# Last two softmax tiles moved to the first short phase, output weights loaded in halves, statistics behind the routing of block one, and another order of the first stage

## The diff under test

- First stage: SyncE loads both context halves and the first two units first, then x; later x tiles come from ScalarE's queue, and SyncE stores keys and values between its unit loads. ScalarE splits a unit one step earlier, the statistics of x tile 0 stand behind the context split, and the reciprocal of tile i stands behind the low part of unit i (of unit 1 for tile 0).
- Heads: `prod` is one tile used twice, `masked` is two, so that both last tiles can wait masked.
- Phase 0: of the softmax only tile 5's last part is left. Exponentials, sums and splits of tiles 6 and 7 move to the start of phase 1, their stores to its pair 10; waits for all stores stand ahead of phase 2.
- Output weights are loaded in two halves, each as soon as its own buffer half is free.
- Feed-forward: in `slot(1)` VectorE's statistics of block 2 stand behind the routing of block 1.

The diff without most of its context:

```diff
@@ -63,6 +63,7 @@
     XB = 3
+    KEYS_AT, VALUES_AT = 6, HKV + 6
     with ExitStack() as ctx:
@@ -139,23 +140,33 @@
-    def load_x(i):
-        wait(sp, xn_ready, i - XB + 1)
-        sp.dma_start(x_in[:, i % XB], a["x"][i * P:(i + 1) * P, :]).then_inc(x_in_sem[i % XB], 16)
+    def store_keys(gp):
+        sp.wait_ge(k_roped, gp + 1)
+        for c in range(2):
+            sp.dma_start(scratch["keys"][c, gp * P:(gp + 1) * P, :], k_rot[:, 2 * c, :]).then_inc(k_stored, 16)
...
+    def store_values(g):
+        sp.wait_ge(v_lo_ready, g + 1)
+        for c, part in enumerate((v_hi, v_lo)):
+            sp.dma_start(scratch["values"][c, g], part[:, g % 2].bitcast(F32)).then_inc(v_stored[g % 2], 16)
...
         sp.dma_start(ctx_raw[:, half(h)], src).then_inc(ctx_in[h], 16)
-        if h == 0:
-            load_unit(0)
-            load_x(0)
-    load_unit(1)
-    load_x(1)
-    load_x(2)
+        load_unit(h)
+    for i in range(XB):
+        sp.dma_start(x_in[:, i], a["x"][i * P:(i + 1) * P, :]).then_inc(x_in_sem[i], 16)
     for n in range(2, UNITS):
         load_unit(n)
-        if n + 1 < NLN:
-            load_x(n + 1)
+        if n >= KEYS_AT and n % 2 == 0 and (n - KEYS_AT) // 2 < GP:
+            store_keys((n - KEYS_AT) // 2)
+        if n >= VALUES_AT:
+            store_values(n - VALUES_AT)
+    for g in range(UNITS - VALUES_AT, HKV):
+        store_values(g)
+    sp.wait_ge(k_stored, 32 * GP)
+    for i in range(2):
+        sp.wait_ge(v_stored[i], 32 * HKV // 2)
@@ -195,6 +206,10 @@
+    def load_x(i):
+        act.wait_ge(xn_ready, i - XB + 1)
+        act.dma_start(x_in[:, i % XB], a["x"][i * P:(i + 1) * P, :]).then_inc(x_in_sem[i % XB], 16)
@@ -212,16 +227,6 @@
-    def store_keys(gp):
-        act.wait_ge(k_roped, gp + 1)
-        for c in range(2):
-            act.dma_start(scratch["keys"][c, gp * P:(gp + 1) * P, :], k_rot[:, 2 * c, :]).then_inc(k_stored, 16)
...
-    def store_values(g):
-        act.wait_ge(v_lo_ready, g + 1)
-        for c, part in enumerate((v_hi, v_lo)):
-            act.dma_start(scratch["values"][c, g], part[:, g % 2].bitcast(F32)).then_inc(v_stored[g % 2], 16)
@@ -229,23 +234,19 @@
         nc.scalar.copy(ctx_hi[:, half(h)], ctx_raw[:, half(h)]).then_inc(ctx_hi_ready, 1)
+        if h == 0:
+            split_unit(0)
     for n in range(NU + 2):
-        split_unit(n)
+        if n + 1 < UNITS:
+            split_unit(n + 1)
         if n < NLN:
             normalise(n)
+        if n + XB < NLN:
+            load_x(n + XB)
         if HKV <= n - 1 < NU:
...
-        if 0 <= n - 2 < HKV and (n - 2) % 2 == 1:
-            store_keys((n - 2) // 2)
-        if n - 2 >= HKV:
-            store_values(n - 2 - HKV)
...
-    act.wait_ge(k_stored, 32 * GP)
-    for i in range(2):
-        act.wait_ge(v_stored[i], 32 * HKV // 2)
@@ -262,15 +263,16 @@
     pool.wait_ge(constants_ready, 1)
-    reciprocal_deviation(0)
     for n in range(UNITS):
...
                                     ALU.subtract).then_inc(w_lo_ready, 1)
-        if n + 1 < NLN:
-            reciprocal_deviation(n + 1)
+        if n == 1:
+            reciprocal_deviation(0)
+        if 1 <= n < NLN:
+            reciprocal_deviation(n)
@@ -311,11 +313,11 @@
-    statistics(0)
     for h in range(2):
...
                                 ALU.subtract).then_inc(ctx_lo_ready, 1)
+    statistics(0)
     dve.wait_ge(tables_in, 32)
@@ -369,12 +371,12 @@
     sin_q = sb("sin_q", [P, S])
-    mask = sb("mask", [P, B, S])
-    prod = sb("prod", [P, 2, S])
+    prod = sb("prod", [P, S])
     rot = sb("rot", [P, 2, S])
...
     q_lo = sb("q_lo", [P, 2, S], F32R)
-    masked = sb("masked", [P, S])
+    mask = sb("mask", [P, B, S])
+    masked = sb("masked", [P, 2, S])
     shifted = sb("shifted", [P, NBLK, BLK])
@@ -395,6 +397,12 @@
 p_left = sb("p_left", [P, HP - EARLY_P, 2, S], F32R)
+last_rows = sb("last_rows", [P, NC, HW])
+gate_x = sb("gate_x", [P, 1])
+gate_f = sb("gate_f", [P, 1])
+tanh_x = sb("tanh_x", [P, 1])
+tanh_f = sb("tanh_f", [P, 1])
+sb("gate_edge", [P, 28])
 vt_left = sb("vt_left", [P, 2, HKV, P], F32R)
@@ -516,7 +519,7 @@
 p_in = [sem(f"p_in{i}") for i in range(HP)]
-wo_in = [sem(f"wo_in{i}") for i in range(WO_BUFS)]
+wo_in = [[sem(f"wo_in{i}_{h}") for h in range(2)] for i in range(WO_BUFS)]
 gate_in = sem("gate_x_in")
@@ -597,6 +600,11 @@
+def all_stored(eng):
...
+    for i in range(2):
+        eng.wait_ge(pt_stored[i], 32 * HP * B // 2)
@@ -694,8 +702,9 @@
-        wait(sp, wo_lo_ready, 2 * (k - WO_BUFS) + 2)
-        sp.dma_start(wo_raw[:, k % WO_BUFS], a["wo"][k // HP % NH, k % HP]).then_inc(wo_in[k % WO_BUFS], 16)
+        for h in range(2):
+            wait(sp, wo_lo_ready, 2 * (k - WO_BUFS) + h + 1)
+            sp.dma_start(wo_raw[:, k % WO_BUFS, h], a["wo"][k // HP % NH, k % HP][:, h]).then_inc(wo_in[k % WO_BUFS][h], 16)
@@ -758,25 +767,22 @@
     load_wo(3)
-    sp.wait_ge(masked_ready, HEAD_STEPS)
+    sp.wait_ge(st_done, HEAD_STEPS)
     first_probs(10)
...
     load_wo(5)
-    store_probs(LAST_G, 5)
     first_probs(12)
...
     load_wo(7)
+    store_probs(LAST_G, 5)
     first_probs(14)
     load_wo(8)
-    store_probs(LAST_G, 6)
     first_probs(15)
...
     load_wo(10)
-    store_probs(LAST_G, 7)
-    for i in range(2):
-        sp.wait_ge(pt_stored[i], 32 * HP * B // 2)
+    sp.wait_ge(masked_ready, HEAD_STEPS)
     sp.dma_start(gate_x[:], a["g_xattn"]).then_inc(gate_in, 16)
@@ -785,12 +791,18 @@
         for hp in range(HP):
+            if phase == 0 and hp == P_LAG:
+                sp.wait_ge(pt_stored[1], 32 * (HP * B // 2 - 1))
+            if phase == 1 and hp == 10:
+                store_probs(LAST_G, 6)
+                store_probs(LAST_G, 7)
             if hp in upcoming and rnd * HP + upcoming[hp] < ROUNDS * HP:
...
                 replace_probs(due // HP + 1, due % HP)
-            if phase == 1 and hp == 0:
+            if phase == 2 and hp == 0:
+                all_stored(sp)
                 load_values(1)
@@ -877,6 +889,8 @@
         pe.wait_ge(wo_lo_ready, u + 1)
+        if k == HP + 1 and h == 0:
+            pe.wait_ge(inv_ready, HEAD_STEPS)
         earlier = k - 2 if k >= HP + 2 else k - 1
@@ -1096,15 +1110,8 @@
-        if hp == 0:
-            exponentials(LAST_G, 6)
+        if hp == 1:
             turned_high(LAST_G, 5)
-        elif hp == 2:
-            exponentials(LAST_G, 7)
-        elif hp == 3:
-            turned_high(LAST_G, 6)
-        elif hp == 5:
-            turned_high(LAST_G, 7)
         elif hp == 12:
@@ -1115,7 +1122,7 @@
             act.wait_ge(q_done, 2 * HEAD_STEPS - 1 + k)
-        act.wait_ge(wo_in[k % WO_BUFS], 16 * (k // WO_BUFS + 1))
+        act.wait_ge(wo_in[k % WO_BUFS][h], 16 * (k // WO_BUFS + 1))
         wait(act, vw_done, u - 2 * WO_BUFS + 1)
@@ -1145,6 +1152,7 @@
         if at == 0:
+            all_stored(act)
             load_sign_raw(0)
@@ -1238,6 +1246,11 @@
         for hp in range(HP):
+            if phase == 1 and hp == 0:
+                exponentials(LAST_G, 6)
+                exponentials(LAST_G, 7)
+                turned_high(LAST_G, 6)
+                turned_high(LAST_G, 7)
             if long and hp + 3 < HP:
@@ -1369,15 +1382,14 @@
             split_low(k, h)
-        if k == 3:
+        if k == 4:
             turned_low(LAST_G, 5)
-            over_sums(LAST_G, 6)
-        elif k == 6:
-            turned_low(LAST_G, 6)
-            over_sums(LAST_G, 7)
-        elif k == 8:
-            turned_low(LAST_G, 7)
+        elif k == HP + 1:
+            for j in (6, 7):
+                over_sums(LAST_G, j)
+                turned_low(LAST_G, j)
         elif k == 2 * HP:
+            all_stored(pool)
             nc.gpsimd.memset(minus_one[:], -1.0)
@@ -1416,25 +1428,25 @@
         nc.vector.tensor_tensor(rope_ps[:], q1, cos_q[:], ALU.mult)
-        nc.vector.tensor_tensor(prod[:, 0], q2, sin_q[:], ALU.mult).then_inc(prod_ready, 1)
-        nc.vector.tensor_tensor(prod[:, 1], q1, sin_q[:], ALU.mult)
+        nc.vector.tensor_tensor(prod[:], q2, sin_q[:], ALU.mult).then_inc(prod_ready, 1)
         dve.wait_ge(prod_ready, 2 * u + 1)
         wait(dve, q_lo_ready, 2 * u - 1)
-        nc.vector.tensor_tensor(rot[:, 0], rope_ps[:], prod[:, 0], ALU.subtract).then_inc(rot_ready, 1)
+        nc.vector.tensor_tensor(rot[:, 0], rope_ps[:], prod[:], ALU.subtract).then_inc(rot_ready, 1)
         dve.wait_ge(rot_ready, 2 * u + 1)
+        nc.vector.tensor_tensor(prod[:], q1, sin_q[:], ALU.mult)
         nc.vector.tensor_tensor(rope_ps[:], q2, cos_q[:], ALU.mult).then_inc(prod_ready, 1)
...
         wait(dve, q_lo_ready, 2 * u)
-        nc.vector.tensor_tensor(rot[:, 1], rope_ps[:], prod[:, 1], ALU.add).then_inc(rot_ready, 1)
+        nc.vector.tensor_tensor(rot[:, 1], rope_ps[:], prod[:], ALU.add).then_inc(rot_ready, 1)
...
         dve.wait_ge(st_done, STEPS_G * g + j + 1)
-        nc.vector.tensor_tensor(masked[:], st_ps[:], mask[:, j % B], ALU.add).then_inc(masked_ready, 1)
```

(37 more changed lines are left out.)

## The program it belongs to

```python
def reference(x, ctx, mask, g_xattn, g_ffn, wq, wk, wv, wo, weight, bias, gate_w, in_channel_scale, out_channel_scale):
    # x (4, 512, 1024), ctx (4, 64, 1024); 32 query heads, 8 key/value heads, 128 wide
    h = layernorm(x)
    q = rope(heads(h @ wq)); k = rope(heads(ctx @ wk)); v = heads(ctx @ wv)   # k and v shared by 4 query heads
    attn = softmax(q @ k.T / sqrt(128) + mask)
    x = x + tanh(g_xattn) * (merge(attn @ v) @ wo)
    h = layernorm(x)
    routing = softmax(h @ gate_w.T)                                          # 8 experts
    f = (h * (routing @ in_channel_scale)) @ sign(weight).T * (routing @ out_channel_scale) + bias
    return x + tanh(g_ffn) * f
```

## Where the time went without the edit

| what | value |
|---|---|
| median of three | 1513.62 us (1512.69 to 1514.01) |
| profiled execution | 1511.08 us, span 1509.3 us |
| TensorE busy | 1459.8 us (97%) |
| VectorE, GpSimd, ScalarE busy | 990.7, 718.8, 568.8 us |
| mean granted clock of TensorE | 0.994 |
| chain that ended last | 84% TensorE, 3% issue, 2% GpSimd, 2% DMA |

### Profiler output for the unedited kernel

How to read it: one execution, slowest core, us unless ns; L and a number is a source line. 1 busy time by engine, 2 the same in 40 slices (tenths; PEclk the granted TensorE clock), 3 DMA queues, 4 the chain that set the end, 5 groups by cost and what they waited for, 6 DMA issues and landing times.

```text
span 1509.3 us, 21232 instructions
## 1 busy us (share of the span) xinstructions
PE 1459.8 (97%) x6800; PEld 1205.7 (80%) x6800; DVE 990.7 (66%) x2117; ACT 568.8 (38%) x927; POOL 718.8 (48%) x594
## 2 busy tenths in 40 slices
PE   6989999999999999999999978999999999999998
PEld 5878888888888888888888856887887887878887
DVE  5837788888888887788888885436346246535653
ACT  5732222222222222222222266438348347124542
POOL 5744455554655546545555465325226235025554
PEclk9999999999999999999999999999999999999999
DMA  7830222122221222122211497889989979742321
GB/s 271 292 116 15 80 82 70 50 68 69 76 69 42 76 69 69 56 76 76 69 61 52 102 310 232 271 271 295 328 300 297 338 271 304 259 168 84 112 75 65
DMA packets 105441, 225.99 MB, mean 150 GB/s; under 512 B 11104, under 2 KB 21856, under 8 KB 105248
## 3 DMA queue, kind: packets, MB, share of 16 engines
q1 hardware_dynamic: 99184, 213.30, 43.9%
q10 hardware_dynamic: 6192, 11.86, 2.1%
HBM read 167.45 MB, written 57.67 MB: 149 GB/s over the span
## 4 chain that ended last, share of the span: by engine, by line
PE 84%; issue 3%; POOL 2%; DMA 2%; SPq 1%; DVE 1%; ACT 1%; POOLq 0%; ACTq 0%; DVEq 0%
PE bank L51 19%; PE bank L53 18%; PE bank L52 18%; PE bank L903 7%; PE bank L904 7%; PE bank L905 7%; PE bank L927 5%; DMA w_raw<-in_wo 1%; POOL last_rows L1358 1%; SPq L688 1%; PE bank L942 1%; POOL feed L1350 0%; POOL w_lo L1363 0%; PE bank L951 0%; PE bank L974 0%
## 5 line engine op out<-in xcount | busy, mean ns | idle before, releaser
L51 PE MATMUL bank<-x_hi,w_hi 128*128 128x512 f32 x1024 | 399.9, 391 | 3.9 <-PEq L66 3.9
L52 PE MATMUL bank<-x_lo,w_hi 128*128 128x512 f32 x1024 | 399.6, 390 | 0.0
L53 PE MATMUL bank<-x_hi,w_lo 128*128 128x512 f32 x1024 | 399.6, 390 | 0.0
L1363 POOL TENSOR_TENSOR w_lo<-w_raw,w_hi 128x512 fp32r<-128x512 f32 x128 | 162.4, 1291 | 235.6 <-ACT w_hi L1120 235.6
L1297 POOL TENSOR_TENSOR q_lo<-rot,q_hi 128x512 fp32r<-128x512 f32 x128 | 164.9, 1294 | 185.6 <-ACT q_hi L1061 185.4
L51 PEld LDWEIGHTS bank<-x_hi,w_hi 128*128 128x128 f32 x1024 | 192.9, 188 | 44.2 <-issue 4.1
L52 PEld LDWEIGHTS bank<-x_lo,w_hi 128*128 128x128 f32 x1024 | 193.0, 188 | 40.1
L53 PEld LDWEIGHTS bank<-x_hi,w_lo 128*128 128x128 f32 x1024 | 192.9, 188 | 40.1
L1061 ACT CAST q_hi<-rot 128x512 fp32r<-128x512 f32 x128 | 79.6, 622 | 344.2 <-DVE rot L1423 290.7
L1502 DVE TENSOR_TENSOR project<-bank,project 64x512 fp32r<-64x512 f32 x128 | 87.4, 683 | 166.7 <-ACT project L1128 164.7
L1304 POOL TENSOR_TENSOR pt_lo<-pt,pt_hi 128x512 fp32r<-128x512 f32 x64 | 82.4, 1288 | 144.4 <-ACT pt_hi L1071 144.3
(11 more groups left out here) (141 smaller groups left out, 2632.3 us busy)
## 6 DMA issues: line engine op xcount, KB each, us to landing
project<-probs_scratch SPq DMA_DIRECT2D x160, 256.0 KB, 6.3
w_raw<-in_wo SPq DMA_DIRECT2D x64, 512.0 KB, 5.0
p_left<-probs_scratch SPq DMA_DIRECT2D x96, 256.0 KB, 6.6
w_raw<-in_wq SPq DMA_DIRECT2D x32, 512.0 KB, 5.2
probs_scratch<-pt_hi SPq DMA_DIRECT2D x64, 256.0 KB, 2.6
probs_scratch<-pt_lo SPq DMA_DIRECT2D x64, 256.0 KB, 3.2
x_in<-in_x SPq DMA_DIRECT2D x16, 512.0 KB, 5.4
last_rows<-in_x SPq DMA_DIRECT2D x8, 1024.0 KB, 9.2
```

The costliest lines, as they stand in the source:

```text
L51: pe.matmul(out, hi, rhs_hi, start=first, stop=False, **kw)
L52: pe.matmul(out, hi, rhs_lo, start=False, stop=False, **kw)
L53: return pe.matmul(out, lo, rhs_hi, start=False, stop=last, **kw)
L1363: nc.gpsimd.tensor_tensor(wo_lo[:, i, h], wo_raw[:, i, h], wo_hi[:, i, h].bitcast(F32), ALU.subtract).then_inc(wo_lo_ready, 1)
```

## Forecast, written ahead of the run

The prediction took TensorE to bound the kernel almost everywhere, leaving 49.5 us of idle time and lower-clock stretches to win. Its terms, 4 + 9.5 + 2.5 = 16 us of 1513.6, gave 1498 us, range 1489 to 1507.

## On the chip

Change in run time: -1.5%.

The changed kernel takes 1490.74 us (median of four, 1489.37 to 1491.03) beside 1513.82 us for the kernel before (1512.69 to 1514.33): ratio 0.9847, 95% interval 0.983 to 0.9864, so 23.1 us less where 16 were forecast.

A forecast was written before the change was run, and what follows sets the result against it.

The forecast's parts named there:

- The bound: Almost the whole kernel: TensorE busy 1459.8 of 1509.3 us, so only 49.5 us idle and lower-clock stretches can be won.
- the smaller scratch tile and the doubled masked tile: Where TensorE is never idle: the shorter prod buffer and the doubled masked buffer should be worth nothing.
- First stage, forecast 4 us: First stage: start about 2.5 us earlier and about 1.5 us less waiting in the loop, 4 us.
- The start: First stage: TensorE starts about 2.5 us earlier, without GpSimd's statistics wait and with one x load less ahead.
- The loop: First stage's loop: about 1.5 us less waiting, since ScalarE no longer holds the stores.
- First long phase, forecast 9.5 us: From 860 to 980, TensorE idle 14.4 us: late output weights and the last tile's softmax leave; 9.5 us won.
- the halves: First long phase: output weights loaded in halves shorten their wait by 1 to 2 us, counted as 1.5.
- the forecast's other terms: First long phase: 4.5 us idle between 930 and 940, 1 us of clock, 2.5 us of waits between splits.
- Nothing comes back: Short phase: moved softmax fits into roughly 19 us (48 matmuls of 0.39 us) before the next value product, costing nothing.
- Last stage, forecast 2.5 us: From 1355 to 1365, idle 2.5 us, clock 0.83: routing first removes most of both; 2.5 us, part may return.
- The way to the other side: Store waits hold first-stage weight loads, moved softmax holds short-phase value products: over 18 us, 1517 us; slower 0.04.
- The forecast's three terms: First stage 4 us, first long phase 9.5 us, final part 2.5 us: 16 us.

## Looking back

### Why the kernel became faster, and by more than forecast

The main cause is that two stretches in which TensorE stood or ran at the lower clock were emptied: the first long phase became 11.8 us shorter (77.5 to 65.7) and the first stage 10.1 us shorter (89.16 to 79.02 until the first query matmul). With the softmax of the last two tiles put back alone, the first long phase took 77.2 us again; with the whole old first stage put back alone, the first query came at 87.4 us. The last stage gave 4.8 us, and phases 2 to 7 took 7.0 us back, 5.4 of them in phase 2.

1. *The bound.* The forecast said that only TensorE's idle time and its time at the lower clock can be won. That held: its busy time fell by 3.9 us and its idle time by 16.3 us (1509.3 less 1459.8, against 1489.1 less 1455.9), together the 20.2 us. The query stage, where the forecast expected nothing of the smaller scratch tile and the doubled masked tile, changed by 0.4 us.

2. *First stage, forecast 4 us, measured 10.1. This term was mis-sized, in both its parts.* (The old stage took 89.2 us in one profile and 87.4 in another, so the gain is 8.4 to 10.1 us.) The start came 5.0 us earlier and not 2.5. The forecast counted the statistics and reciprocal ahead of the first low part of the weights, but not that ScalarE had to split both context halves before the first weights; the first products need only one half, and with the split between the halves TensorE began at 8.97, while the second was still being split. The loop gave 5.1 us and not 1.5: up to the first query, TensorE's idle time behind its start fell from 9.7 (5.8 in the loop, 3.9 at the hand-over) to 5.9 us, and TensorE's busy time over the same 512 matmuls fell by the other 1.3 us (65.5 to 64.1). With the key and value stores alone put back into ScalarE's program, the first query came at 90.5 us: where ScalarE also loads x, the stores' place is worth 11.5 us in this stage (7.7 us between the spans), more than the whole gain. In that kernel a circle of three engines shows: VectorE's rotation waited 5.9 us for key stores to land, ScalarE waited 2.9 us for the rotation before it issued the next and split no weights meanwhile, and TensorE waited 12.0 us for the low part of x. ScalarE also waited 6.0 us for value stores to land.
   The forecast's reason, that ScalarE no longer holds the stores, is not what the kernel before shows: there the rotation never waited for a store, and TensorE's 5.8 us in the loop were ten waits for GpSimd's low part of the weights, which follows ScalarE's split; after the change none is left. That fits the split one step earlier; the stores' move is then what keeps the loop free once ScalarE also loads x. The early split wasn't tried alone, nor were the stores moved with x still loaded by SyncE, so the shares stay open.
   The Trainium skill, *DMA: Bandwidth & Descriptors*, "Issuing engines are not separate DMA queues", says that DMAs issued by different engines share the same 16 DMA engines, and that using several issuers only saves the sequencer's time. By that rule no bandwidth was to be had from the move, and the gain lies in what an in-order program can do while it doesn't wait; the 2.0 us that ScalarE stood for one rotation agrees. The same page, "Queues, rings and completion order", says that within a queue each DMA engine takes descriptors in ring order; by it a small store could land later behind 512 KB loads of its own queue. The runs don't settle that: both queues held such loads, key stores landed later from ScalarE's (4.9 against 2.4 us), and value stores later from SyncE's (3.4 and 4.1 against 1.7 and 1.9 us).

3. *First long phase, forecast 9.5 us, measured 11.8.* That the last softmax held this phase was right; its engines' part and its queue's part were not tried apart. With the last two tiles' softmax put back there alone, the phase took 77.2 us, within 0.3 us of the kernel before, and TensorE waited 7.2 us for VectorE's low parts of the value products (6.4 in the kernel before). In the changed kernel it is idle there for 1.4 us instead of 10.6 and busy for 64.3 instead of 66.9. The term that was too small is the halves, for which the forecast took 1.5 us: with whole blocks the phase took 70.0 us, so the moved softmax alone gave 7.5 us (77.5 to 70.0; the forecast's other terms make 8.0), and the halves another 4.3, or 3.6 against the mean of the five profiles with the changed code there. The two overlap, since 11.5 and 4.3 exceed 11.8: with the softmax in the way, the halves changed the phase by 0.3 us (77.5 to 77.2), which is within the scatter.

4. *"Nothing comes back" is the step that failed.* The forecast moved the softmax into the short phase because it fitted there before the next value product. It held for the engines, but not for the forecast's reason: 48 matmuls of 0.39 us were counted as a gap of 19 us, but matmuls overlap (the 212 of this phase took 47.6 us, one every 0.23 us), so the gap was 10.9 us. The softmax held VectorE for 13.3 us, until 954.05, and the value product started at 950.75. It cost nothing, since the next one began only at 962.99 and VectorE had its low parts done by 958.2: phase 1 stayed at 47.6 us, with TensorE never idle. The step failed for the queue. Because the softmax now lives into phase 1, the second pair of values and the small tables, whose place in on-chip memory it still uses, load at the start of phase 2. The issue of one small table there took 4.67 us, the weights behind it came late (8.15 and 8.37 us to land, where the median is 5.2), TensorE idled for 3.9 us instead of 0.8 and its clock was 0.83 for one window of 10 us. With these loads at pair 14 of phase 1 instead, phase 2 took 62.5 us (68.0 in the changed kernel, 62.6 before) and the kernel 1486.14 us, ratio 0.9821 (0.9798 to 0.9843) beside 0.9847 (0.983 to 0.9864), which overlap; which of these loads cost the most wasn't tried. Load them only when their room is free, but ahead of the phase that is short of weights. The other 1.6 us of phases 3 to 7 stay unexplained and lie within the scatter (268.4 to 274.2 us in profiles with the same code there).

5. *Last stage, forecast 2.5 us, measured 4.8. Mis-sized.* The order of statistics and routing alone is worth 3.2 us: with it undone the stage took 166.2 instead of 163.0 us. The remaining 1.6 us go with the lower clock behind the wait in the profile of before (0.84 in the window from 1351 to 1361; in the kernel with the order undone it stayed at 1.00 behind the same wait). The forecast had discounted its gain, as part might return in the next wait; nothing returned, as TensorE had no wait left in this stage.

6. *The way to the other side*, store waits in SyncE's queue that hold weight loads in the first stage, did not come about: up to the first query, TensorE's waits after its start came from the low part of x (2.8 us), ScalarE's normalisation (0.3) and the hand-over to the next stage (2.8), none from weights.

The sum, by stage: 10.1 + 0.4 + 11.8 - 7.0 + 4.8 = 20.1, against 20.2 us between the spans (rounding). The forecast's three terms were each too low, by 10.7 us together, and the loads in phase 2, for which it had no term, took back 5.4 us, half of that; the medians lie another 2.9 us further apart than the spans, so 1498 us was 7.3 us too high and inside its range.

### What to carry to other kernels

When a piece of work moves to a quieter place, list the loads that can't start until its buffers are free, and ask which weights their issue will hold in the same queue; the engines had room here, the queue had not. In an in-order program a store costs what the engine can't do while it waits to issue it, so put it where the next instruction isn't urgent. Cut the traces at landmarks of the same work before judging a change with several parts: gains of 27 us and losses of 7 stood behind one number.

### What the runs showed that was not expected

- A table of 32 rows with one number each took 4.67 us to issue on SyncE's queue behind 1 MB of values (6.08 before, 3.60 with the loads in phase 1), while the two issues behind it took 0.42 and 0.43 us. What inside the queue holds it wasn't tried.
- The same wait of TensorE in the last stage (2.8 and 2.9 us, same code around it) was followed by a window at 0.84 of the clock in one profile and by one at 1.00 in another; it changed the stage by 1.6 us.
- Halving transfers from 512 to 256 KB left the median time from issue to landing where it was (5.0 and 5.2 us), and yet helped (70.0 to 65.7 us in the first long phase). Each half leaves as soon as its own half of the buffer is free.
